# Gate and up products of both items side by side in one pass of an expert loop

## The chip, the cores and the metric

The kernel runs on one core of a Trainium2 chip. The time is what the device takes for one execution, in microseconds (us): median of three runs before the change 329.46, from 329.03 to 329.47.

Engines by the names of the profile: PE is TensorE (PEld its weight loads), DVE is VectorE, ACT is ScalarE, POOL is GpSimd, SP is SyncE, which here only issues DMAs. Each runs its own program in order; they meet at semaphores.

## The reference

One block of a vision transformer on 16 images of 96x96 pixels, 576 tokens of width 192. The last part, a mixture of experts, is what the change is about:

```python
h = tok(x)                                    # patches, convolution, positions
h = h + attn(layernorm(h))                    # 12 heads, fake quantization
xs = layernorm(h).reshape(-1, 192)            # 576 tokens
sig = sigmoid(xs @ Wg.T)                      # 128 experts
topk_idx = top_k(sig + e_bias, 6)             # 6 experts for each token
w = sig[topk_idx] / sum * 2.5
for each expert e:                            # rows xb: the tokens that chose e
    g, u = split(xb @ W_gate_up[e])           # 192 -> 2 x 464
    routed[rows] += (silu(g) * u) @ W_down[e] * w
shared = silu(xs @ Wsg) * (xs @ Wsu) @ Wsd
return h + routed + shared
```

All of it is float32 outside the attention's quantized part.

## The kernel before

The first 130 us are patches and attention. To some 180 us follow the router and the shared expert; the experts are then sorted by how many tokens chose them, and a loop over **passes** does the routed part. There are 13 passes, 12 of them in a loop whose count is a register (`more`), and one behind it.

A pass has two **items** of 128 rows each. The upper item (0) is the first 128 rows of a large expert. The lower item (1) is the next 64 rows of the same expert (`REST`) and the 64 rows of a small one. So a pass needs the weights of two experts: `b_gu` and `b_d` (gate and up, down of the large one, `RING` = 2 buffers) and `s_gu` and `s_d` (the small one, one buffer each).

An item goes through these steps, each with its function:
- GpSimd copies its row numbers to `at` (`take`, L525) and gathers the rows `xt` with an indirect DMA (`rows_of_item`, L530)
- TensorE turns them (`turn_x`, L1070), ScalarE copies them out of PSUM to `xT` (`turned_rows`, L761)
- TensorE multiplies by gate and up. The 192 input columns are 128 and 64: the 128 are a full-height matmul, the 64 of gate and of up lie in two halves of the array and run together. `upper_product` (L1102 to L1108) does so with 128 output columns, `lower_product` (L1113 to L1121) with two halves of 64 output columns, one for each expert
- ScalarE takes silu of the gate (`gated`, L769); VectorE multiplies by the up half and by the token's weight (`product`, L1541)
- TensorE turns the result in four parts (`turn_inner`, L1126), VectorE copies it to `innerT` (`turned_inner`, L1545)
- TensorE does the down product (`upper_down`, L1136; `lower_down`, L1142 and L1143), counted by `yy_done`; VectorE copies it to `yrow` (`out_of`, L1549)
- GpSimd adds `yrow` to the sums in HBM with an accumulating indirect DMA (`add_upper` L535, `add_lower` L540)

Beside that each pass prepares row lists of a later pass: VectorE builds `one_hot` (L1505, L1510), TensorE multiplies it by row numbers (`ids`, L1064), VectorE writes `rows_at` (L1515 to L1521).

In the array, a **form** is how a matmul divides it: 128x128, two halves of 64 rows (64x128), two halves of 64 columns (128x64), or four quarters (64x64).

The order of TensorE in a turn of the loop is: turn_inner(0), lower_product, turn_x(0) of the next pass, upper_down, turn_inner(1), upper_product of the next pass, turn_x(1), ids, lower_down. All of it, with the waits, is written out by hand. `silu_g`, `inner`, `innerT` and `xT` have one buffer for both items; the gate goes to PSUM bank 0, the up half to bank 1.

SyncE issues the loads of weights in this loop, which the change does not touch:

```python
with sp.Fori(0, more) as i:
    done = sp.snap(i + 1)
    sp.wait_ge(u_done[1], done)
    load_small_gu(small)                      # L395, small_gu_loaded
    sp.wait_ge(big_gu_loaded, 16 * (i + 2))
    load_big_gu(big, slot)                    # L385
    sp.wait_ge(yy_done, 2 * (i + 1))
    load_small_d(small)                       # L399
    sp.wait_ge(big_d_loaded, 16 * (i + 2))
    load_big_d(big, slot)                     # L390
```

Ahead of it stand one load of s_gu and of s_d and two of b_gu and of b_d.

Of the kernel before, what the change touches and what calls it, by code (L numbers as in the profile page):

```python
# [11 lines left out]
ALU = mybir.AluOpType  # L12
# [36 lines left out]
THIRDS = 3 * INNER  # L49
DOWN_PARTS = 4  # L50
# [82 lines left out]
def vit_tower(nc, patches, conv_w, conv_b, pos_table, w_in, w_out, w_gate, e_bias,  # L133
# [7 lines left out]
    with ExitStack() as ctx:  # L141
# [316 lines left out]
        def _(pool):  # L458
# [84 lines left out]
            for n in range(STEPS):  # L543
# [9 lines left out]
                if n == ROWS_STEP:  # L553

                    pool.wait_ge(z_stored, 16)
                    pool.wait_ge(z_dummy, 16)
                    pool.wait_ge(w_stored, 16)
                    pool.wait_ge(xt_zeroed, 1)
                    pool.wait_ge(listed, 1)
                    for j in range(2):  # L560
                        take(j, 0, 1)
                        rows_of_item(j)
# [5 lines left out]
            for j in range(2):  # L568
# [3 lines left out]
                take(j, 1, 2)  # L572
# [3 lines left out]
            with pool.Fori(0, more) as i:  # L576
# [6 lines left out]
                for j in range(2):  # L583

                    pool.wait_ge(listed, after)
# [37 lines left out]
        def _(act):  # L623
# [135 lines left out]
            def turned_rows(j):  # L759

                act.activation(xT[:, :, :], ps[:, 4, 0:2 * ROWS].rearrange("p (a c) -> p a c", a=2), ACT.Copy).then_inc(xT_ready[j], 1)  # L761
# [5 lines left out]
            def gated(j):  # L767

                act.activation(silu_g[:], ps[:, 0, 0:INNER], ACT.Silu).then_inc(silu_ready[j], 1)  # L769
# [33 lines left out]
            act.wait_ge(g_done[0], 1)  # L803
            gated(0)
# [3 lines left out]
            note_lower(big, small)  # L808
            shared_rows(STEPS - 1)

            with act.Fori(0, more) as i:
                now = act.snap(i + 1)
                soon = act.snap(i + 2)

                act.wait_ge(g_done[1], now)
# [5 lines left out]
                act.wait_ge(xT_done[0], soon)  # L821
                turned_rows(0)
                big, small = expert(i + 1), expert(i + (RANKS + 1))
                act.wait_ge(x_loaded[0], 16 * soon)
                act.sem_inc(act_passed, 1)
                note_upper(big)

                act.wait_ge(g_done[0], soon)
                act.wait_ge(inner_ready[1], now)
                gated(0)  # L830
                act.wait_ge(xT_done[1], soon)
                turned_rows(1)
                act.wait_ge(x_loaded[1], 16 * soon)
                act.sem_inc(act_passed, 1)
# [12 lines left out]
        def _(pe):  # L847
# [252 lines left out]
            def upper_product(slot, now):  # L1100

                pe.matmul(ps[:, 0, 0:INNER], xT[:, 0, :], big_upper(slot, 0), start=True, stop=False)  # L1102
                pe.wait_ge(b_low_ready, now)
                pe.sem_inc(pe_passed, 1)
# [568 lines left out]
```

## Time and profile before

| | |
|---|---|
| median of three runs | 329.46 us |
| the profiled execution: own time, span | 329.48 us, 327.6 us |
| TensorE busy, share of the span | 254.0 us, 78% |
| VectorE, ScalarE, GpSimd busy | 172.0, 108.5, 131.0 us |
| chain of waits: TensorE, VectorE, issue, DMA, GpSimd | 62%, 15%, 7%, 5%, 5% |
| moved by the DMA engines | 45.96 MB |

The span goes from the first to the last instruction of the profiled execution; the own time is what the device reported for it. The expert loop runs from 181 to 304 us. In rows of a timeline, the first number is the start in us from the start of the span, the second the time from the start of the first to the end of the last instruction of the row. The end of a matmul is modelled and reaches past the start of the next; the distance from start to start is what a step takes. An x4 is four instructions, and a float32 matmul shows as two.

### The profile page before, as it was taken

What the parts mean: (1) busy time and instruction counts of PE and PEld (TensorE: products, weight loads), DVE (VectorE), ACT (ScalarE), POOL (GpSimd) and SP (SyncE); (2) the same over time, 40 slices, a digit from 0 to 9 for tenths busy, and PEclk for the clock granted to TensorE, in tenths of its full rate; (3) what the DMA queues carried; (4) which work ended last, traced back from release to release, by engine and by line L of the source; (5) the groups of instructions that cost most, each with busy time, mean ns of one, the idle gap of its engine ahead of it and who ended that gap; (6) DMA issues with size and microseconds to landing.
All of it is one profiled execution on the core that took longest, in us unless ns stands there. A gap on an engine that the chain in (4) does not pass through costs nothing.

```text
span 327.6 us, 5723 instructions
## 1 busy us (share of the span) xinstructions
PE 254.0 (78%) x1639; PEld 151.1 (46%) x1639; DVE 172.0 (53%) x423; ACT 108.5 (33%) x239; POOL 131.0 (40%) x154
## 2 busy tenths in 40 slices
PE   4998951030728639999999999999999999999800
PEld 1784631030615414466557554645556455565500
DVE  0066489935635886763500456554556555656414
ACT  0044359823344423434325231332313223133100
POOL 8100000290300040225523266666666666666540
PEclk9999985555556978999999999999999999999985
DMA  7940000000000014302920378998889878778435
GB/s 246 316 171 0 1 0 1 0 2 0 0 0 2 0 41 129 95 0 51 367 74 12 134 212 270 277 280 239 261 253 283 273 237 248 244 252 282 119 76 166
DMA packets 20107, 45.96 MB, mean 140 GB/s; under 512 B 3751, under 2 KB 10292, under 8 KB 20094
## 3 DMA queue, kind: packets, MB, share of 16 engines
q1 hardware_dynamic: 13392, 38.27, 34.6%
q0 software_dynamic: 6032, 7.01, 9.5%
q10 hardware_dynamic: 670, 0.53, 0.6%
q8 instruction: 6, 0.10, 0.1%
q14 instruction: 7, 0.06, 0.1%
HBM read 42.83 MB, written 5.43 MB: 147 GB/s over the span
## 4 chain that ended last, share of the span: by engine, by line
PE 62%; DVE 15%; issue 7%; DMA 5%; POOL 5%; ACT 3%; SPq 1%; ACTq 0%; POOLq 0%; DVEq 0%
PE ps L1142 5%; PE ps L861 4%; PE ps L1136 4%; PE ps L1126 4%; PE ps L1106 4%; PE ps L1108 4%; PE ps L1113 3%; PE ps L1120 3%; PE ps L1116 3%; PE ps L1027 3%; PE ps L1102 3%; PE ps L891 2%; PE ps L995 2%; PE ps L1070 2%; PE ps L991 2%
## 5 line engine op out<-in xcount | busy, mean ns | idle before, releaser
L530 POOL DMA_INDIRECT xt<-z_rows,at x28 | 36.7, 1309 | 21.0 <-POOL at L525 20.2
L769 ACT ACTIVATE silu_g<-ps 128x464 f32<-128x464 f32 x26 | 14.5, 558 | 66.9 <-PE ps L1118 45.2
L474 POOL PARTITION_ALL_REDUCE gm<-am x10 | 4.6, 464 | 79.0 <-DVE am L1432 13.8
L1541 DVE SCALAR_TENSOR_TENSOR inner<-ps,cur,silu_g 128x464 f32<-128x464 f32 x26 | 18.2, 701 | 32.4 <-PE ps L1108 20.2
L1549 DVE COPY yrow<-ps 128x192 f32<-128x192 f32 x26 | 9.3, 358 | 31.9 <-DMA sums_low<-yrow,at 12.9
L525 POOL COPY at<-rows_at 128x1 int32 (+1 forms) x54 | 21.3, 395 | 11.7 <-ACT cur L777 9.4
L535 POOL DMA_INDIRECT sums_up<-yrow,at x13 | 20.9, 1606 | 11.0 <-ACT cur L782 5.9
L540 POOL DMA_INDIRECT sums_low<-yrow,at x13 | 20.8, 1598 | 10.5 <-POOL at L525 10.1
L851 PE MATMUL ps<-idle 128*128 128x512 bf16 x61 | 18.6, 468 | 8.2 <-DVEq L1435 7.0
L518 POOL TENSOR_TENSOR sh_i<-sh_g,sh_u 128x464 f32<-128x464 f32 x9 | 10.5, 1170 | 35.4 <-ACT sh_u L744 25.1
L1505 DVE TENSOR_TENSOR one_hot<-place,slot_b 96x1152 bf16<-96x1152 bf16 x15 | 20.2, 1348 | 1.7 <-issue 1.7
L1545 DVE COPY innerT<-ps 116x512 f32<-116x512 f32 x26 | 17.9, 690 | 4.5 <-PE ps L1126 3.5
L1142 PE MATMUL ps<-b_d,innerT 116*64 x104 | 19.7, 332 | 0.8 <-DVE innerT L1545 0.8
L1143 PE MATMUL ps<-s_d,innerT 116*64 116x192 f32 x104 | 19.7, 332 | 0.0
L1136 PE MATMUL ps<-b_d,innerT 116*128 x104 | 19.2, 327 | 0.0
L913 PE MATMUL ps<-ident_b,v_rep 96*108 96x96 bf16 x32 | 3.2, 293 | 19.9 <-POOL v_rep L486 19.9
L861 PE MATMUL ps<-cw,xp 128*96 128x192 f32 x72 | 15.1, 366 | 3.7 <-DMA xp<-in_patches 3.7
L1136 PEld LDWEIGHTS ps<-b_d,innerT 116*128 116x128 f32 x104 | 16.6, 190 | 0.7 <-issue 0.7
L1126 PE MATMUL ps<-cst,inner 128*116 128x128 f32 x104 | 16.3, 279 | 0.0
L861 PEld LDWEIGHTS ps<-cw,xp 128*96 128x96 f32 x72 | 12.6, 182 | 6.4 <-issue 6.1
L851 PEld LDWEIGHTS ps<-idle 128*128 128x128 bf16 x61 | 6.8, 116 | 17.9 <-DVEq L1435 7.3
L1142 PEld LDWEIGHTS ps<-b_d,innerT 116*64 116x64 f32 x104 | 13.2, 136 | 2.6 <-issue 1.0
(256 smaller groups left out, 602.2 us busy)
## 6 DMA issues: line engine op xcount, KB each, us to landing
b_gu<-in_w_gate_up SPq DMA_DIRECT2D x14, 696.0 KB
s_gu<-in_w_gate_up SPq DMA_DIRECT2D x13, 696.0 KB, 4.6
b_d<-in_w_down SPq DMA_DIRECT2D x14, 384.0 KB
s_d<-in_w_down SPq DMA_DIRECT2D x13, 384.0 KB, 3.3
xp<-in_patches SPq DMA_DIRECT2D x6, 288.0 KB, 9.4
sh_gu<-in_ws_gu SPq DMA_DIRECT2D x2, 696.0 KB, 11.0
sums_low<-zrow POOLq DMA_DIRECT2D x1, 1008.0 KB
sh_d<-in_ws_down SPq DMA_DIRECT2D x2, 384.0 KB, 12.7
```

The lines of the kernel that those rows point to most:

```text
L525: pool.tensor_copy(at[:, j:j + 1], rows_at[:, bass.ds(column, 1), which:which + 1].rearrange("p a b -> p (a b)")).then_inc(at_ready[j], 1)
L530: pool.indirect_dma_start(xt[:, j, :], None, z_rows[:, :], bass.IndirectOffsetOnAxis(at[:, j:j + 1], 0), bounds_check=last_x, oob_is_err=F ...
L535: pool.indirect_dma_start(sums_up[:, :], bass.IndirectOffsetOnAxis(at[:, 2:3], 0), yrow[:, 0, :], None, bounds_check=last_up, oob_is_err=F ...
L540: pool.indirect_dma_start(sums_low[:, :], bass.IndirectOffsetOnAxis(at[:, 3:4], 0), yrow[:, 1, :], None, bounds_check=last_low, oob_is_err ...
L851: pe.matmul(ps[:, bank, :], idle[:, 0:128], idle[:, :], start=True, stop=True)
L861: pe.matmul(dst, xp[:, t, c, :], cw[:, c, :], start=(c == 0), stop=False)
L1126: mm = pe.transpose(ps[0:DOWN_ROWS, 2, c * ROWS:(c + 1) * ROWS], inner[:, c * DOWN_ROWS:(c + 1) * DOWN_ROWS], ident)
L1136: mm = pe.matmul(ps[:, 3, 0:D], innerT[:, c, :], big_down(slot, c), start=(c == 0), stop=(c == DOWN_PARTS - 1))
L1142: pe.matmul(ps[0:REST, 3, 0:D], innerT[:, c, 0:REST], big_down(slot, c), start=(c == 0), stop=(c == DOWN_PARTS - 1))
L1143: mm = pe.matmul(ps[REST:ROWS, 3, 0:D], innerT[:, c, REST:ROWS], s_d[0:DOWN_ROWS, c, :], start=(c == 0), stop=(c == DOWN_PARTS - 1))
L1505: dve.tensor_tensor(one_hot[:, :, 0:CAP], place[:, :, bass.ds(big, 1)].to_broadcast([TT, NT, CAP]), slot_b[:, :].unsqueeze(1).to_broadcast ...
L1541: dve.scalar_tensor_tensor(inner[:], ps[:, 1, 0:INNER], cur[:, j:j + 1], silu_g[:], ALU.mult, ALU.mult).then_inc(inner_ready[j], 1)
```

## The change

TensorE's order in a turn becomes: turn_x(0) of the next pass, ids, turn_inner(0), `upper_first` (the full-height gate and up matmuls of the next pass's upper item), upper_down, turn_x(1), turn_inner(1), `upper_last` (its 64-row parts), lower_product **of the next pass**, lower_down. The prologue does the products of both items of pass 0; the pass behind the loop has no product left. In `lower_product` the 64-row parts come first, then the full-height ones.

`silu_g`, `inner`, `innerT` and `xT` get a buffer for each item, and gate and up of the two items four PSUM banks (0, 5 and 1, 7). ScalarE's and VectorE's programs follow the new order: both gates are taken at the end of a turn, and both products after them. The copies `take` go from GpSimd to VectorE, GpSimd waits for `at_ready`. Behind the loop add_upper no longer waits for the last `lower_added`. On VectorE the one-hot lists are built one pass further ahead, with the first pair in the prologue.

```diff
...
+GATE_BANKS, UP_BANKS = (0, 5), (1, 7)
...
-        xT = moe("xT", [128, 2, ROWS])
-        silu_g = moe("silu_g", [ROWS, INNER])
-        inner = moe("inner", [ROWS, INNER])
-        innerT = moe("innerT", [DOWN_ROWS, DOWN_PARTS, ROWS])
+        xT = moe("xT", [128, 2, 2, ROWS])
+        silu_g = moe("silu_g", [ROWS, 2, INNER])
+        inner = moe("inner", [ROWS, 2, INNER])
+        innerT = moe("innerT", [DOWN_ROWS, 2, DOWN_PARTS, ROWS])
...
-            def take(j, column, turn):
-
-                which = (0, 1, 0, 2)[j]
-                pool.tensor_copy(at[:, j:j + 1], rows_at[:, bass.ds(column, 1), which:which + 1].rearrange("p a b -> p (a b)")).then_inc(at_ready[j], 1)
-                pool.wait_ge(at_ready[j], turn)
-
...
-                    pool.wait_ge(listed, after)
+                    pool.wait_ge(at_ready[j], after)
                     pool.wait_ge(x_loaded[j], landed_x)
                     pool.wait_ge(xT_done[j], soon)
                     pool.wait_ge(noted[j], soon)
-                    pool.sem_inc(pool_passed, 1)
-                    take(j, soon, after)
                     pool.sem_inc(pool_passed, 1)
                     rows_of_item(j)
                     if j == 0:
                         pool.wait_ge(upper_added, landed)
                         pool.sem_inc(pool_passed, 1)
-                        take(2, i, now)
+                        pool.wait_ge(at_ready[2], now)
                         pool.wait_ge(y_ready[0], now)
                         pool.sem_inc(pool_passed, 1)
                         add_upper()
                     else:
                         pool.wait_ge(lower_added, landed)
                         pool.sem_inc(pool_passed, 1)
-                        take(3, i, now)
+                        pool.wait_ge(at_ready[3], now)
...
             pool.wait_ge(upper_added, 16 * passes)
             pool.sem_inc(pool_passed, 1)
-            take(2, more, passes)
-            pool.wait_ge(lower_added, 16 * passes)
-            pool.sem_inc(pool_passed, 1)
-            take(3, more, passes)
+            pool.wait_ge(at_ready[2], passes)
             pool.wait_ge(y_ready[0], passes)
             pool.sem_inc(pool_passed, 1)
             add_upper()
+            pool.wait_ge(lower_added, 16 * passes)
+            pool.sem_inc(pool_passed, 1)
+            pool.wait_ge(at_ready[3], passes)
             pool.wait_ge(y_ready[1], passes + 1)
             pool.sem_inc(pool_passed, 1)
...
                 act.wait_ge(g_done[1], now)
-                act.wait_ge(inner_ready[0], now)
-                gated(1)
-                act.wait_ge(big_gu_loaded, 16 * soon)
...
                 note_lower(big, small)
-
-            act.wait_ge(g_done[1], passes)
-            act.wait_ge(inner_ready[0], passes)
-            gated(1)
+                act.wait_ge(g_done[0], soon)
+                gated(0)
+                act.wait_ge(g_done[1], soon)
+                gated(1)
...
+            def upper_first(slot):
+
                 for up in range(2):
+                    pe.matmul(ps[:, (GATE_BANKS, UP_BANKS)[up][0], 0:INNER], xT[:, 0, 0, :], big_upper(slot, up), start=True, stop=False)
+
+            def upper_last():
+
+                for up in range(2):
+                    mm = pe.matmul(ps[:, (GATE_BANKS, UP_BANKS)[up][0], 0:INNER], xT[lower_d(up), 0, 1, :], b_low[lower_d(up), :], start=False, stop=True)
+                    mm.then_inc((g_done, u_done)[up][0], 1)
...
+                banks = [GATE_BANKS[1], UP_BANKS[1]]
                 for up in range(2):
+                    pe.matmul(ps[some[0], banks[up], 0:INNER], xT[lower_d(up), 1, 1, some[0]], b_low[lower_d(up), :], start=True, stop=False)
                 for up in range(2):
+                    pe.matmul(ps[some[1], banks[up], 0:INNER], xT[lower_d(up), 1, 1, some[1]], s_gu[lower_d(up), 2 * INNER:THIRDS], start=True, stop=False)
+                for up in range(2):
+                    pe.matmul(ps[some[0], banks[up], 0:INNER], xT[:, 1, 0, some[0]], big_upper(slot, up), start=False, stop=True)
+                    mm = pe.matmul(ps[some[1], banks[up], 0:INNER], xT[:, 1, 0, some[1]], s_gu[:, up * INNER:(up + 1) * INNER], start=False, stop=True)
+                    mm.then_inc((g_done, u_done)[up][1], 1)
...
-                lower_product(slot)
+            pe.wait_ge(small_gu_loaded, 16)
+            pe.wait_ge(xT_ready[1], 1)
+            lower_product(0)
...
-                rest_and_small(slot, now)
                 pe.wait_ge(x_loaded[0], 16 * soon)
+                pe.wait_ge(xT_ready[1], now)
+                pe.sem_inc(pe_passed, 1)
                 turn_x(0)
-                down_of_upper(slot, now)
-                pe.wait_ge(inner_ready[1], now)
-                turn_inner(1)
-
-                pe.wait_ge(big_gu_loaded, 16 * soon)
-                pe.wait_ge(xT_ready[0], soon)
-                pe.wait_ge(silu_ready[1], now)
-                upper_product(other, soon)
-                pe.wait_ge(x_loaded[1], 16 * soon)
-                turn_x(1)
                 pe.wait_ge(one_hot_ready, 2 * i + 8)
                 pe.wait_ge(listed, i + 3)
                 pe.sem_inc(pe_passed, 1)
                 ids()
+                pe.wait_ge(inner_ready[0], now)
+                pe.sem_inc(pe_passed, 1)
+                turn_inner(0)
+
+                pe.wait_ge(big_gu_loaded, 16 * soon)
+                pe.wait_ge(xT_ready[0], soon)
+                pe.wait_ge(silu_ready[0], now)
+                pe.sem_inc(pe_passed, 1)
+                upper_first(other)
+                down_of_upper(slot, now)
+                pe.wait_ge(x_loaded[1], 16 * soon)
+                pe.sem_inc(pe_passed, 1)
+                turn_x(1)
+                pe.wait_ge(inner_ready[1], now)
+                pe.sem_inc(pe_passed, 1)
+                turn_inner(1)
+
+                pe.wait_ge(b_low_ready, soon)
+                pe.sem_inc(pe_passed, 1)
+                upper_last()
+                pe.wait_ge(small_gu_loaded, 16 * soon)
+                pe.wait_ge(xT_ready[1], soon)
+                pe.wait_ge(silu_ready[1], now)
+                pe.sem_inc(pe_passed, 1)
+                lower_product(other)
                 down_of_lower(slot, now)
...
+            def take(j, column):
+
+                which = (0, 1, 0, 2)[j]
+                dve.tensor_copy(at[:, j:j + 1], rows_at[:, bass.ds(column, 1), which:which + 1].rearrange("p a b -> p (a b)")).then_inc(at_ready[j], 1)
+
...
+                dve.wait_ge(listed, i + 3)
+                dve.wait_ge(x_loaded[0], 16 * soon)
+                take(0, soon)
+                dve.wait_ge(iT_done[0], now)
+                turned_inner(0)
+                hot_of_small(expert(i + (RANKS + AHEAD + 1)))
+                big_ahead = expert(i + (AHEAD + 1))
+                dve.wait_ge(upper_added, 16 * now)
+                take(2, i)
+                dve.wait_ge(yy_done, 2 * i + 1)
+                out_of(0)
+                dve.wait_ge(iT_done[1], now)
+                turned_inner(1)
+                dve.wait_ge(x_loaded[1], 16 * soon)
+                take(1, soon)
+                hot_of_big(big_ahead)
+                for j in range(2):
+                    product_of(j, soon)
                 dve.wait_ge(lower_added, 16 * now)
+                take(3, i)
                 dve.wait_ge(yy_done, 2 * i + 2)
                 out_of(1)
...
```

## Rows read from the trace of the kernel before

**Rows 1.** Busy time in one pass: engines' busy us, TensorE's clock, DMA share, GB/s.
```profile
core 0: us, PE busy (x) PEld busy (x) DVE busy (x) ACT busy (x) POOL busy (x), PEclk, DMA share, GB/s
237.90:248.10 10.20, 10.20 (x74) 5.57 (x73) 5.80 (x11) 2.96 (x8) 6.89 (x9) 1.00 0.85 261
```

**Rows 2.** Timeline of TensorE in one pass: start, time, line, tiles, form, count.
```profile
237.93 0.60 PE L1126 MATMUL ps<-cst,inner 128*116 128x128 f32 x4
238.37 0.94 PE L1102 MATMUL ps<-b_gu,xT 128*128 x2
239.24 1.05 PE L1106 MATMUL ps<-b_low,xT 64*128 64x464 f32 x4
240.22 1.04 PE L1108 MATMUL ps<-b_gu,xT 128*128 x2
241.10 0.38 PE L1070 MATMUL ps<-cst,xt 128*128 128x128 f32 x2
241.32 0.45 PE L1064 MATMUL ps<-ids_b,one_hot 96*128 96x3 bf16 x12
241.70 0.38 PE L1142 MATMUL ps<-b_d,innerT 116*64 x1
...
243.15 0.65 PE L1126 MATMUL ps<-cst,inner 128*116 128x128 f32 x4
243.73 0.60 PE L1113 MATMUL ps<-b_gu,xT 128*64 x1
...
244.66 0.61 PE L1116 MATMUL ps<-b_low,xT 64*64 64x464 f32 x2
...
245.60 0.60 PE L1120 MATMUL ps<-b_gu,xT 128*64 x1
...
246.53 0.44 PE L1070 MATMUL ps<-cst,xt 128*128 128x128 f32 x2
246.81 1.47 PE L1136 MATMUL ps<-b_d,innerT 116*128 x8
248.11 0.60 PE L1126 MATMUL ps<-cst,inner 128*116 128x128 f32 x4
```

**Rows 3.** Timeline of SyncE in the same pass.
```profile
243.44 0.34 SPq L399 DMA_DIRECT2D s_d<-in_w_down  x1
244.11 0.34 SPq L390 DMA_DIRECT2D b_d<-in_w_down  x1
246.80 0.34 SPq L395 DMA_DIRECT2D s_gu<-in_w_gate_up  x1
247.47 0.34 SPq L385 DMA_DIRECT2D b_gu<-in_w_gate_up  x1
```

**Rows 4.** Waits of SyncE from 196 to 300 us: total, times, longest.
```profile
SPq L399 <- PE ps L1143: 56.0, 10, 5.9
SPq L395 <- PE ps L1121: 3.8, 10, 0.4
```

**Rows 5.** The s_gu loads of L395, 180 to 300 us: issue to landing.
```profile
DMA to landing us min/median/max: 3.8/4.6/6.2
```

**Rows 6.** Timeline of GpSimd: one gather, its idle time after the copy.
```profile
245.12 1.06 POOL L530 DMA_INDIRECT xt<-z_rows,at  x1 [0.80 <-POOL at L525]
```

**Rows 7.** Timeline of TensorE, start of the loop.
```profile
181.39 0.65 PE L1126 MATMUL ps<-cst,inner 128*116 128x128 f32 x4
```

**Rows 8.** The end: timelines of TensorE and VectorE, the chain of waits, SyncE.
```profile
310.45 0.35 PE L1142 MATMUL ps<-b_d,innerT 116*64 x1 [0.83 <-DVE innerT L1545]
...
312.01 0.36 DVE L1549 COPY yrow<-ps 128x192 f32<-128x192 f32 x1 [1.66 <-PE ps L1143]
...
308.32 2.76 DMA sums_low<-yrow,at
...
317.26 0.94 SPq L437 DMA_DIRECT2D last<-sums_low  x2
```

**Rows 9.** An idle stretch of TensorE, and the stretch after it with its clock.
```profile
46.29 1.43 PE L901 MATMUL ps<-k_blk,q_q 96*64 96x216 bf16 x16 [2.55 <-DVE q_q L1323]
...
46.70:50.00 3.30, 2.04 (x24) 1.64 (x22) 3.30 (x6) 0.69 (x3) 0.00 (x0) 0.50 0.00 0
```

More of the change, by code:

```diff
@@ L571, in _ @@
                 pool.wait_ge(noted[j], 1)
-                take(j, 1, 2)
+                pool.wait_ge(at_ready[j], 2)
                 rows_of_item(j)
@@ L813, in _ @@
                 soon = act.snap(i + 2)
+                big, small = expert(i + 1), expert(i + (RANKS + 1))
+                act.wait_ge(xT_done[0], soon)
+                turned_rows(0)
+                act.wait_ge(x_loaded[0], 16 * soon)
+                act.wait_ge(inner_ready[0], now)
+                act.sem_inc(act_passed, 1)
+                note_upper(big)
+                act.wait_ge(big_gu_loaded, 16 * soon)
                 act.wait_ge(g_done[1], now)
-                act.wait_ge(inner_ready[0], now)
-                gated(1)
-                act.wait_ge(big_gu_loaded, 16 * soon)
                 act.sem_inc(act_passed, 1)
                 lower_rows((i + 1) % RING)
[L821 to L830, printed above, removed]
                 act.wait_ge(xT_done[1], soon)
@@ L1119, in lower_product @@
-                mm.then_inc(g_done[1], 1)
-                pe.matmul(ps[some[0], 1, 0:INNER], xT[:, 0, some[0]], big_upper(slot, 1), start=False, stop=True)
-                pe.matmul(ps[some[1], 1, 0:INNER], xT[:, 0, some[1]], s_gu[:, INNER:2 * INNER], start=False, stop=True).then_inc(u_done[1], 1)
+                    pe.matmul(ps[some[1], banks[up], 0:INNER], xT[lower_d(up), 1, 1, some[1]], s_gu[lower_d(up), 2 * INNER:THIRDS], start=True, stop=False)
[3 more added lines that the diff above has]
+                    mm.then_inc((g_done, u_done)[up][1], 1)
@@ L1135, in upper_down @@
                 for c in range(DOWN_PARTS):
-                    mm = pe.matmul(ps[:, 3, 0:D], innerT[:, c, :], big_down(slot, c), start=(c == 0), stop=(c == DOWN_PARTS - 1))
+                    mm = pe.matmul(ps[:, 3, 0:D], innerT[:, 0, c, :], big_down(slot, c), start=(c == 0), stop=(c == DOWN_PARTS - 1))
                 mm.then_inc(yy_done, 1)
@@ L1539, in product, with product_of @@
             def product(j):
-                dve.scalar_tensor_tensor(inner[:], ps[:, 1, 0:INNER], cur[:, j:j + 1], silu_g[:], ALU.mult, ALU.mult).then_inc(inner_ready[j], 1)
+                dve.scalar_tensor_tensor(inner[:, j, :], ps[:, UP_BANKS[j], 0:INNER], cur[:, j:j + 1], silu_g[:, j, :], ALU.mult, ALU.mult).then_inc(inner_ready[j], 1)
             def turned_inner(j):
-                dve.tensor_copy(innerT[:, :, :], ps[0:DOWN_ROWS, 2, 0:DOWN_PARTS * ROWS].rearrange("p (a c) -> p a c", c=ROWS)).then_inc(iT_ready[j], 1)
+                dve.tensor_copy(innerT[:, j, :, :], ps[0:DOWN_ROWS, 2, 0:DOWN_PARTS * ROWS].rearrange("p (a c) -> p a c", c=ROWS)).then_inc(iT_ready[j], 1)
             def out_of(j):
                 dve.tensor_copy(yrow[:, j, :], ps[:, 3, 0:D]).then_inc(y_ready[j], 1)
-            dve.wait_ge(u_done[0], 1)
-            dve.wait_ge(silu_ready[0], 1)
-            dve.wait_ge(noted[0], 1)
-            product(0)
+            hot_of_big(expert(AHEAD))
+            hot_of_small(expert(RANKS + AHEAD))
+            def product_of(j, turn):
+                dve.wait_ge(u_done[j], turn)
+                dve.wait_ge(silu_ready[j], turn)
+                dve.wait_ge(noted[j], turn)
+                product(j)
+            dve.wait_ge(listed, AHEAD)
+            for j in range(2):
+                dve.wait_ge(x_loaded[j], 16)
+                take(j, 1)
+            for j in range(2):
+                product_of(j, 1)
             dve.wait_ge(sh_y_ready, SHARED_TILES + 1)
@@ L1577, in _ @@
                 turned_inner(1)
+                dve.wait_ge(x_loaded[1], 16 * soon)
+                take(1, soon)
                 hot_of_big(big_ahead)
-                dve.wait_ge(u_done[0], soon)
-                dve.wait_ge(silu_ready[0], soon)
-                dve.wait_ge(noted[0], soon)
-                product(0)
-                dve.wait_ge(ids_done, i + 4)
-                found_rows()
-                dve.wait_ge(found_ready, i + 4)
-                list_rows(i + AHEAD)
+                for j in range(2):
+                    product_of(j, soon)
                 dve.wait_ge(lower_added, 16 * now)
+                take(3, i)
                 dve.wait_ge(yy_done, 2 * i + 2)
@@ L1592, in _ @@
             turned_inner(0)
-            dve.wait_ge(u_done[1], passes)
-            dve.wait_ge(silu_ready[1], passes)
-            dve.wait_ge(noted[1], passes)
-            product(1)
             dve.wait_ge(upper_added, 16 * passes)
+            take(2, more)
             dve.wait_ge(yy_done, 2 * more + 1)
@@ L1602, in _ @@
             dve.wait_ge(lower_added, 16 * passes)
+            take(3, more)
             dve.wait_ge(yy_done, 2 * passes)
```

66 lines of the change are left out of this document (28 added, 38 removed).

## The prediction

> **What bounds the kernel now.** I read four views: the busy shares by pass, the timeline of TensorE in one pass, the issues and waits of SyncE, and the end of the run. The busy shares come first. In a pass of the expert loop TensorE is busy 10.20 of 10.20 us at full clock, VectorE 5.80, GpSimd 6.89, and the DMA engines 0.85 [rows 1]. So a pass lasts as long as TensorE's list. The timeline shows that list twice over: `turn_inner(0)` starts at 237.93 and again at 248.11, 10.18 us apart, and nothing in between waits [rows 2]. There are 13 passes, 12 of them in the loop.
>
> The same rows show what a change of array form costs. A matmul of 464 columns is two pieces. A pair that follows its own form takes 0.77 to 0.78 (0.94 less what hangs over the end, or 1.55 for two). The gaps from start to start are larger around a change: L1102 0.87, L1106 (64 rows) 0.98, L1108 0.88, L1113 0.93, L1116 0.94, L1120 0.93 [rows 2]. That is 0.15 to 0.20 for each of eight changes.
>
> Then SyncE, whose program is not touched. In a pass it issues s_d at 243.44, b_d at 244.11, s_gu at 246.80 and b_gu at 247.47 [rows 3]. It waits in two places: 5.6 us a pass for the end of the lower item's down product (`yy_done`), and 0.38 for `u_done[1]` [rows 4]. From the start of `lower_down`, 241.70, to the s_d issue are 1.74 us [rows 2, 3]. An s_gu takes 3.8 to 6.2 us from issue to landing, median 4.6 [rows 5]. Today none of that is on the path: the s_gu issued at 246.80 is used by the next pass's L1114, at 243.73 + 10.18 = 253.91, 7.1 us later.
>
> **The change part by part.**
>
> *Array forms.* Four changes remain: into `upper_last`, into the 64x64 part, into the 128x64 part, and back at `turn_x(0)`. `lower_down` now follows the same form. From the rows, start to start: turn_x(0) 0.28, ids 0.31 (0.38 less the change behind it), turn_inner(0) 0.44, upper_first 1.55, upper_down 1.30, turn_x(1) 0.22, turn_inner(1) 0.53 (0.44 and the drain ahead of a change), upper_last 0.98: 5.61 together. Then lower_product 0.94 + 1.60 = 2.54 and lower_down 1.40 [rows 2]. The sum is 9.55 us, 0.63 less than today. This is what TensorE would need if it waited for nothing.
>
> *Row numbers copied by VectorE.* Four copies a pass leave GpSimd. There each stands for 0.2 us and for the 0.80 us that GpSimd then sits before its DMA instruction [rows 6]. No copy of this size on VectorE is in the rows; I bound it by 0 (overlapped with its neighbour) and by GpSimd's 0.2, and take 0.2. VectorE goes from 5.8 to 6.6 us in a pass of at least 9.55, so neither engine is near the bound and the gain on GpSimd buys nothing. Were this cover gone, the copy ahead of `turned_inner(0)` would delay upper_down by at most 0.2.
>
> *`lower_product` one pass ahead, and the load that it needs.* This is the step that decides. In pass i of the loop TensorE now multiplies item i+1 and waits for `small_gu_loaded` at 16(i+2); before it waited for 16(i+1). The prologue of SyncE loads one s_gu, and its loop adds one in each turn, so the product in turn i needs the s_gu that SyncE issues in its own turn i. SyncE gets there only after the end of its turn i-1, and that turn waits for `yy_done` of `lower_down` in TensorE's turn i-1. The wait for `u_done[1]` is then long satisfied, but it stands behind the other one in the same queue. What is queued behind `yy_done` is s_d, b_d and then s_gu; who waits for s_gu is lower_product, and behind it lower_down. That closes a ring, and one pass is one time round it:
> - lower_down's start to the s_d issue: 1.74, less 0.05 because no form changes there: 1.69 [rows 2, 3]
> - s_d to b_d: 0.67; b_d to s_gu: 2.69 less the 0.38 waited for `u_done[1]`: 2.31 [rows 3, 4]. These 2.3 us are the loop's turn and its register loads, and stay.
> - s_gu to landing: at least 3.8, at most 6.2; I take the median, 4.6, because b_d stands nearly as far ahead of it as now [rows 5]
> - release of TensorE 0.1, lower_product 2.5 [rows 2]
>
> The sum is 11.87 us, against 9.55 for TensorE's own list: TensorE stands still for about 2.3 us in each turn, ahead of lower_product. Eleven turns (1 to 11) go round the ring; turn 0 does not, its s_gu being issued as soon as the prologue's lower_product is done. The 0.63 us of the array forms are hidden under the stall.
>
> The Trainium skill (DMA: Bandwidth & Descriptors, Anatomy of one DMA — SWDGE (gpsimd) path) puts a transfer at a fixed 2.0 us and its bytes at 436 GB/s. By that, an s_gu (696 KB) would land in 3.6 us, the ring would be an estimated 10.9 and the total about 335. The shortest of this case's rows, 3.8, is already above it, with b_gu issued 0.67 behind.
>
> *Both ends.* The loop of TensorE started at 181.39 [rows 7]; the prologue gains lower_product, so now at 183.8 (2.54 less 0.1 for a change that goes). The first lower_down starts at 183.8 + 5.61 + 2.54 = 191.9. The eleventh ring ends at 191.9 + 11 x 11.87 = 322.5, the start of the loop's last lower_down. From there: 1.45 to turn_inner(0), which is now exposed to VectorE (0.60 and 0.83 idle), 1.30 upper_down, 1.43 again, and 1.56 to the last `out_of`, 0.36: 7.5 [rows 2, 8]. The last add starts 0.8 later and lands 2.8 after that, 11.1; SyncE then reads sums_low back, and from that issue, 317.26, to the end of the span are 10.3 [rows 6, 8]. So the end is 21.4 behind: 322.5 + 21.4 = 343.9 us of span. The profiled execution took 329.48 with a span of 327.6, so 1.9 lies around it: 345.8, to be set against 329.48, which is within 0.02 of the median of 329.46.
>
> **The rivals.**
>
> *TensorE sets the pass (faster).* If the s_gu were in time, a pass would be 9.55: 191.9 + 11 x 9.55 + 21.4 + 1.9 = 320.3. For it: TensorE has no idle time today, and 0.63 us a pass really goes. Against it: the load would have to land within 4.6 - 2.3 = 2.3 us of its issue, and no s_gu of 12 did under 3.8. The total equals today's at a ring of 10.39, a landing in 3.1 us; from there on the change is slower.
>
> *The load lands late in every pass.* Moved next to b_d and to the gathers, the s_gu may see what the slowest one saw, 6.2: 11 x 1.6 = 17.6 more, 363. Against it: the busy share of the DMA engines falls when the same bytes have 11.9 us instead of 10.2.
>
> *The clock falls in the stall.* After an idle stretch of 2.55 us ahead of L901 the granted clock was at 0.50, that is 1.2 GHz, in the stretch that follows, and the stall forecast here is about as long [rows 9]. TensorE's part of the ring is lower_product (2.5) and the 1.5 us of lower_down to its end. At half clock in every turn that is 4.0 x 11 = 44 us more, 390; a fall in one turn of four gives 357. The Trainium skill (TensorE: Matmul & The Clock Gate, Why this matters for your kernels) names idle gaps between bursts of matmuls as what returns the clock to its lower level. By that rule this kernel, which has no such gap in its loop now, gets one in each pass. Against it: gaps under 1 us at full clock did no harm, as before the last L1142 [rows 8], and 2.3 is a little under 2.55.
>
> **How the numbers follow.** The ring at 3.8 to 5.3 us of landing, with the clock mostly up: 0.74, and 337 to 354 with 346 as its value. Late loads in every pass: 0.06, about 363. The clock falling often: 0.15, 355 to 390. TensorE's own list: 0.04, about 320. Something between, near no change: 0.01. A measurement of this kernel tells about 0.2% from no change. So faster 0.04, same 0.01, slower 0.95. The range leaves out the faster case and the upper part of the clock's: 337 to 364.
>
> **What would show it.** TensorE's timeline has an idle stretch of about 2.3 us ahead of the first matmul of lower_product in each turn but the first, put down to the DMA of s_gu; the period from turn to turn is near 11.9. SyncE's wait at L399 stays, and the wait at L395 is gone: s_gu follows b_d by 2.3 us. Start to start, lower_down to turn_x(0) is 1.40 and the 128x64 part takes 1.60; if these are as before, the part on array forms is wrong. GpSimd shows no copy between its DMA instructions. A period of 9.6 without idle time would refute the ring; a period near 11.9 with a landing of 3.8 or 5.5 would only mis-size it; a granted clock under 1.00 in the loop would bring in the rival.

## The result, and the profile after

The changed kernel took 376.09 us (median of four runs, 373.64 to 379.17); the kernel before, on the same chip, 329.25 (328.67 to 329.47). The ratio is 1.143, 95% interval 1.133 to 1.153: slower by 47 us, where 16 were forecast and the range ended at 364. The profiled execution took 379.17 us, the longest of the four, with a span of 377.2, and all sums below are against that one.

From the page of the changed kernel: busy time, two lines of the span in 40 slices (TensorE's busy tenths, its granted clock), the chain of waits by engine and by line, the costliest group that waits for a load, and the loads of s_gu.

```profile
PE 270.0 (72%) x1639; PEld 159.2 (42%) x1639; DVE 179.1 (47%) x479; ACT 107.8 (29%) x239; POOL 111.8 (30%) x100
...
PE   4998710325482999999995977976958868787830
...
PEclk8999955555586799999998969889869889699685
...
PE 45%; DMA 20%; DVE 12%; issue 9%; SPq 6%; ACT 3%; POOL 3%; ACTq 0%; POOLq 0%; DVEq 0%
...
L1107 PE MATMUL ps<-b_low,xT 64*64 64x464 f32 x52 | 19.0, 813 | 32.4 <-DMA s_gu<-in_w_gate_up 32.4
...
s_gu<-in_w_gate_up SPq DMA_DIRECT2D x13, 696.0 KB, 5.4
```

DMA, 5% of the chain before, is 20% of it. L1107 is the first matmul of `lower_product`, and the whole 32.4 us ahead of it are put down to s_gu. The second thing to see is in the clock's line: from its 22nd digit on, at 198 us, where the loop runs, there are digits of 6 and 8 between the nines; one such digit covers 9.4 us, so it mixes both levels of the clock.

The waits of TensorE and of SyncE from 196 to 345 us (total, times, longest); the second answers to [rows 4], and the wait for `u_done[1]` is gone:

```profile
PE ps L1107 <- DMA s_gu<-in_w_gate_up: 29.8, 10, 4.4
```
```profile
SPq L400 <- PE ps L1135: 103.2, 10, 12.1
```

One turn, from the start of `lower_down` to its next start: the timeline of TensorE, then the DMA issues of SyncE (answering to [rows 2] and [rows 3]).

```profile
312.16 0.33 PE L1134 MATMUL ps<-b_d,innerT 116*64 x1
...
313.56 0.44 PE L1061 MATMUL ps<-cst,xt 128*128 128x128 f32 x2
313.84 0.45 PE L1055 MATMUL ps<-ids_b,one_hot 96*128 96x3 bf16 x12
314.15 0.63 PE L1118 MATMUL ps<-cst,inner 128*116 128x128 f32 x4
314.76 1.82 PE L1094 MATMUL ps<-b_gu,xT 128*128 x4
316.42 1.47 PE L1128 MATMUL ps<-b_d,innerT 116*128 x8
317.72 0.38 PE L1061 MATMUL ps<-cst,xt 128*128 128x128 f32 x2
317.94 0.60 PE L1118 MATMUL ps<-cst,inner 128*116 128x128 f32 x4
318.47 1.05 PE L1099 MATMUL ps<-b_low,xT 64*128 64x464 f32 x4
322.98 1.04 PE L1107 MATMUL ps<-b_low,xT 64*64 64x464 f32 x2 [3.47 <-DMA s_gu<-in_w_gate_up]
...
324.74 1.03 PE L1111 MATMUL ps<-b_gu,xT 128*64 x1
```
```profile
313.86 0.34 SPq L400 DMA_DIRECT2D s_d<-in_w_down  x1
314.52 0.34 SPq L391 DMA_DIRECT2D b_d<-in_w_down  x1
316.79 0.34 SPq L396 DMA_DIRECT2D s_gu<-in_w_gate_up  x1
```

The ring stands there as forecast: s_d 1.70 behind `lower_down`, s_gu 2.93 behind s_d, and TensorE idle until s_gu is there, here 6.06 us after its issue. But `lower_product` then takes 4.90 us and not 2.5. Stretches of this and the next turn (columns as in [rows 1]) say why:

```profile
312.16:327.88 15.72, 12.25 (x74) 6.29 (x72) 6.16 (x15) 2.90 (x8) 5.26 (x4) 0.80 0.52 162
319.50:322.98 3.48, 0.02 (x2) 0.03 (x1) 1.70 (x2) 0.56 (x1) 2.22 (x2) 0.78 1.00 363
322.98:327.88 4.90, 4.90 (x16) 1.31 (x18) 0.00 (x0) 0.56 (x1) 0.00 (x0) 0.50 0.11 21
327.88:339.51 11.63, 10.06 (x74) 5.97 (x72) 6.16 (x15) 2.90 (x8) 5.26 (x4) 0.98 0.67 211
```

In the stall (second row) the granted clock goes from 1.00 down to a mean of 0.78, and the whole lower_product (third row) runs at 0.50, 1.2 GHz. In the next turn (fourth row) s_gu landed after 4.11 us and the stall was 1.57; the clock stayed up through lower_product, and that period is 11.63, next to the 11.87 of the prediction. It is the only one of eleven turns like that. In the other ten the stall was 2.30 to 4.45 us and the clock fell.

The eleven periods add up to 354.32 - 193.48 = 160.84 us, 14.62 each, 2.75 above the forecast: landings of 5.45 on average for 4.6 (0.85), lower_product 4.22 for 2.54 (1.68), 0.14 between the start of lower_down and the s_d issue where the clock came back late, and 0.08 in small differences.

### The profile page after: what moved, and what is told of

Read it like the earlier page. It is cut to its first block, busy times and chain, and to the rows that moved or that the text cites. A ratio compares the mean times of both kernels' runs of the same rounds, so it can differ in the third digit from the quotient of the medians.

```text
span 377.2 us, 5709 instructions
## 1 busy us (share of the span) xinstructions
PE 270.0 (72%) x1639; PEld 159.2 (42%) x1639; DVE 179.1 (47%) x479; ACT 107.8 (29%) x239; POOL 111.8 (30%) x100
## 4 chain that ended last, share of the span: by engine, by line
PE 45%; DMA 20%; DVE 12%; issue 9%; SPq 6%; ACT 3%; POOL 3%; ACTq 0%; POOLq 0%; DVEq 0%
DMA s_gu<-in_w_gate_up 16%; PE ps L1111 9%; PE ps L1107 5%; PE ps L1134 5%; PE ps L852 3%; SPq L382 3%; PE ps L1018 3%; DMA pos<-in_pos_table 3%; PE ps L842 2%; PE ps L882 2%; PE ps L986 2%; PE ps L982 2%; PE ps L985 2%; PE ps L1007 1%; SPq L391 1%
## 5 line engine op out<-in xcount | busy, mean ns | idle before, releaser
L1107 PE MATMUL ps<-b_low,xT 64*64 64x464 f32 x52 | 19.0, 813 | 32.4 <-DMA s_gu<-in_w_gate_up 32.4
L1111 PE MATMUL ps<-b_gu,xT 128*64 (+1 forms) x52 | 35.6, 828 | 0.0
L1112 PE MATMUL ps<-s_gu,xT 128*64 128x464 f32 x52 | 35.6, 828 | 0.0
L525 POOL DMA_INDIRECT xt<-z_rows,at x28 | 30.3, 1081 | 17.6 <-issue 7.8
L475 POOL PARTITION_ALL_REDUCE gm<-am x10 | 4.6, 464 | 79.3 <-DVE am L1438 13.8
L754 ACT ACTIVATE xT<-ps 128x256 f32<-128x256 f32 x26 | 10.0, 383 | 62.1 <-PE ps L1061 62.1
L1094 PE MATMUL ps<-b_gu,xT 128*128 (+1 forms) x52 | 23.5, 575 | 0.3 <-issue 0.3
L1134 PE MATMUL ps<-b_d,innerT 116*64 x104 | 21.2, 351 | 0.8 <-DVE innerT L1560 0.8
L1134 PEld LDWEIGHTS ps<-b_d,innerT 116*64 116x64 f32 x104 | 16.0, 155 | 13.1 <-issue 10.8
L1107 PEld LDWEIGHTS ps<-b_low,xT 64*64 64x64 f32 x52 | 3.4, 163 | 41.3 <-issue 41.3
L1111 PEld LDWEIGHTS ps<-b_gu,xT 128*64 128x64 f32 x52 | 8.6, 192 | 26.8 <-issue 26.8
```

The lines of the kernel that those rows point to most:

```text
L525: pool.indirect_dma_start(xt[:, j, :], None, z_rows[:, :], bass.IndirectOffsetOnAxis(at[:, j:j + 1], 0), bounds_check=last_x, oob_is_err=F ...
L1094: pe.matmul(ps[:, (GATE_BANKS, UP_BANKS)[up][0], 0:INNER], xT[:, 0, 0, :], big_upper(slot, up), start=True, stop=False)
L1107: pe.matmul(ps[some[0], banks[up], 0:INNER], xT[lower_d(up), 1, 1, some[0]], b_low[lower_d(up), :], start=True, stop=False)
L1111: pe.matmul(ps[some[0], banks[up], 0:INNER], xT[:, 1, 0, some[0]], big_upper(slot, up), start=False, stop=True)
L1112: mm = pe.matmul(ps[some[1], banks[up], 0:INNER], xT[:, 1, 0, some[1]], s_gu[:, up * INNER:(up + 1) * INNER], start=False, stop=True)
L1134: pe.matmul(ps[0:REST, 3, 0:D], innerT[:, 1, c, 0:REST], big_down(slot, c), start=(c == 0), stop=(c == DOWN_PARTS - 1))
```

## The experiments

The theory: two things were added to a rightly drawn ring, the clock that falls in TensorE's stall and a landing of s_gu longer than its median before. The rival: something else holds TensorE or the load, and the clock merely shows it. Each ratio is against the kernel before on the same chip. Line numbers move from kernel to kernel, so the text names the function beside them.

**The ring opened: `e1_loads_turned`.** SyncE's loop is turned by half a turn, so that s_gu no longer stands behind `yy_done`:

```diff
+            sp.wait_ge(u_done[1], 1)
...
+            load_small_gu(expert(RANKS + 1))
...
+            load_big_gu(expert(2), 0)
...
-            with sp.Fori(0, more) as i:
+            with sp.Fori(1, more) as i:
...
+                small_dn, big_dn = expert(i + RANKS), expert(i + 1)
...
-                sp.wait_ge(yy_done, 2 * (i + 1))
...
+                sp.wait_ge(yy_done, 2 * i)
...
+                load_small_d(small_dn)
...
+                load_big_d(big_dn, (i + 1) % RING)
...
+            sp.wait_ge(yy_done, 2 * more)
...
+            load_small_d(expert(more + RANKS))
...
+            load_big_d(expert(more + 1), (more + 1) % RING)
```

> The changed kernel with SyncE's loop turned by half a step: s_gu and b_gu are issued behind u_done[1] of the product that now stands at the end of a turn, and s_d, b_d behind yy_done come after them; same loads, same counts, same buffers. If the ring (lower_down's end, s_d, b_d, s_gu, lower_product) is what costs the time, it opens: no idle stretch ahead of lower_product, clock 1.00 in the loop, a period of about 9.55 us and about 320 us in all. Rival: the DMA engines can't bring the weights any faster; then TensorE still waits for s_gu, the period stays at 12 or more and the time above 345 us.

Measured: 326.53 us against 330.93, ratio 0.986 (0.980 to 0.992). No idle time of TensorE in the loop, clock 1.00, and a period of 9.79; s_gu waits for `u_done[1]` now (L1125 is the last matmul of lower_product here), not for the down product:

```profile
243.92:253.71 9.79, 9.79 (x75) 5.82 (x73) 6.16 (x15) 2.89 (x8) 5.26 (x5) 1.00 0.85 275
```
```profile
SPq L396 <- PE ps L1125: 41.5, 10, 4.2
```

So the order of SyncE's queue is the whole of the loss, and TensorE's own list is 0.24 us longer than the 9.55 of the prediction. Of the 6.7 us that the profiled execution took above 320.3, 2.7 are that; 3.0 lie ahead of the first lower_down of the loop (194.93 for 191.9) and 1.1 behind the last. This version takes less than both kernels, 1.4% less than the one before.

**The clock alone: `e2_busy_in_stall`.** The changed kernel, with spare matmuls where it would stand still:

```diff
                 upper_last()
+                for _ in range(12):
+                    pe.matmul(ps[:, 6, 8:512], idle[:, 0:128], idle[:, 8:512], start=True, stop=True)
                 pe.wait_ge(small_gu_loaded, 16 * soon)
```

> The changed kernel with 12 spare matmuls of 504 columns (bf16, about 0.21 us each, 2.5 us in all) on unused columns of bank 6, just ahead of the wait for s_gu. The ring stays. If the clock falling in the idle stretch is worth what the periods say (14.6 measured, less lower_product 4.2 in place of 2.5, and 0.2 of lower_down), the granted clock stays at 1.00, lower_product takes 2.5 to 2.6, the period is about 12.7 and the time about 355 us. Rival: the clock is only a companion and what is long is the landing of s_gu; then the time stays at 370 to 378.

Measured: 365.58 us, ratio 1.105 (1.098 to 1.112). More work, less time: the clock is 1.00 in every turn and lower_product takes 2.55 every time. A turn whose load is early lasts 12.44, which is what the list with the spare work needs, another with a landing of 6.57 us 13.89:

```profile
212.22:224.66 12.44, 12.44 (x86) 6.91 (x84) 6.16 (x15) 2.90 (x8) 5.26 (x4) 1.00 0.72 218
276.91:290.80 13.89, 12.52 (x87) 6.93 (x84) 6.16 (x15) 2.90 (x8) 5.27 (x4) 1.00 0.60 187
```

The mean period is 13.08, against 14.62. The clock is thus a cause of its own, worth at least 1.5 us a turn. Expected were 12.7 and 355 us. The period came out longer because the landings averaged 5.58, and because in turns with an early load the spare work itself sets 12.44. It also runs in turn 0, which had no stall to fill: the first lower_down starts at 197.63 and not at 193.48.

**The landing alone: `e3_short_s_gu`.** In the loop only `s_gu[:, 2 * INNER:THIRDS]` is loaded, 232 of 696 KB, so the small experts' products are wrong; all waits stay.

> The changed kernel, but in the loop only the last third of the columns of s_gu (232 of 696 KB) is loaded; its first two thirds keep the weights of the first pass, so the small experts' products are not the reference's. If the landing of s_gu is on the ring, a landing shorter by 1.4 us or more (464 KB at 338 GB/s) takes that much off every period: landing 3.3 to 4.0, stall 1 to 1.7 us, and with a stall this short the clock stays at 1.00 in most turns: period about 11, 335 to 342 us. Rival: the landing is set by what else the DMA engines carry (b_gu right behind it), and is 5 or more with a third of the bytes: above 365.

Measured: 338.56 us, ratio 1.023 (1.014 to 1.033), as expected; the landing was 2.9 in the median, below what was expected, and 3.3 on average. The waits of TensorE from 196 to 300 us (L1111 is the first matmul of lower_product here):

```profile
PE ps L1111 <- DMA s_gu<-in_w_gate_up: 7.5, 9, 2.2
```

The mean period is 10.86. The clock fell in one turn only, after its longest idle stretch, 2.23 us.

**The copies of row numbers: `e4_turned_takes_pool` and `e5_before_takes_vector`.** The first is e1 with `take` given back to GpSimd; the second the kernel before with the change's `take` on VectorE and nothing else. From the diff of the second:

```diff
-                    pool.wait_ge(listed, after)
+                    pool.wait_ge(at_ready[j], after)
...
-                    take(j, soon, after)
...
                 turned_inner(0)
+                dve.wait_ge(listed, i + 3)
+                dve.wait_ge(x_loaded[0], 16 * soon)
+                take(0, soon)
```

> As e1_loads_turned, but the row numbers are copied by GpSimd again, as before the change. GpSimd needs 10.1 us a pass in the trace of before (2.6, 2.8, 2.6 and 2.1 us from one indirect DMA to the next), more than TensorE's new 9.55. If so, GpSimd sets the pass: period 10.1 to 10.2 and 326 to 328 us, and the copies' move is worth 6 us once the ring is open. Rival (the copies were never near the path): same time as e1, about 320.

> The kernel before, in its own order of work, with one part of the change alone: VectorE copies the row numbers and GpSimd only waits for them. In the kernel with the SyncE loop turned half a step, giving the copies back to GpSimd cost 16.0 us (342.6 against 326.5 us), because the chain gather, row numbers, gather then went past TensorE's own list. Theory A: the copies are worth something only where TensorE's list is shorter than GpSimd's chain. In the kernel before TensorE's list is 10.18 us a pass and GpSimd's idle ahead of a gather is .80 [rows 6], so it waits too: 0 to -1 us, 328 to 331. Theory B (rival): the copies held GpSimd on the path in the kernel before too, and their removal is worth most of what was measured there, 10 us or more: 316 to 321. Theory C: VectorE's own order puts the copies behind work that ends late, so that the gathers start later: slower by 2 us or more.

Measured: e4 342.56 us, ratio 1.036 (1.028 to 1.044), far off what was expected. e5 329.66, ratio 0.998 (0.994 to 1.001): no difference. In e4 every second turn waits for the gathered rows and lasts 12.0 to 13.8, the others 9.8; one turn of each kind, and the waits of TensorE at turn_x from 196 to 300 us:

```profile
203.09:215.24 12.15, 9.98 (x75) 5.78 (x72) 5.71 (x11) 2.90 (x8) 8.03 (x11) 1.00 0.81 233
215.24:225.07 9.83, 9.83 (x75) 5.82 (x72) 5.71 (x11) 2.89 (x8) 6.13 (x8) 1.00 0.78 262
```
```profile
PE ps L1082 <- DMA xt<-z_rows,at: 8.6, 4, 2.3
```

GpSimd is busy for 6 to 9 us of a turn and still late: its program is a chain of waits, and with its own copies each of its four DMA instructions stands behind a copy and, where it waits for nothing longer, 0.8 us of idle time. In the turns of more than 13 us the granted clock fell as well, after idle stretches of 2.06, 2.11 and 2.26 us; these turns are 1.5 to 1.8 longer than the other late ones. Why only every second turn is late is not shown. The same edit is worth nothing in the order before and 16 us in the new order with the ring open.

e5 shows one thing more. It has s_gu at its old place, and its landings were (180 to 400 us; before, [rows 5]):

```profile
DMA to landing us min/median/max: 4.0/5.3/7.1
```

That is as long as in the changed kernel, 4.1/5.3/6.7. So a landing of 5.3 does not need TensorE's new order. e5 does share the copies' move with the changed kernel, so that move is a rival. Under e1's order of loads it made no such difference: 4.6 on average with the copies on GpSimd (e4), 4.4 with them on VectorE (e1). The likelier reading is that one execution has 4.6 and another 5.3, but with one trace of each kernel it is not shown.

**What is in the window of s_gu: `e7_few_rows_gathered`, `e8_few_rows_added`, `e9_b_gu_held`.** The changed kernel with gathers of 16 of 128 rows; with adds of 16 of 128 rows (both leave out work, so their outputs are wrong); and with b_gu issued only once s_gu has landed:

```diff
# e7
-                    rows_of_item(j)
+                    few_rows_of_item(j)
# e8
-                        add_upper()
+                        few_added_upper()
# e9
                 load_small_gu(small)
+                sp.wait_ge(small_gu_loaded, 16 * (i + 2))
```

> The changed kernel, with one thing left out: inside the loop each gather fetches 16 of its 128 rows (the other rows of x keep what the first gathers left, so the experts' products are not the reference's). All waits and all loads of weights stay. Theory A: s_gu landed 5.45 us after its issue and not 4.6 because the gathers' packets (queue q0) share the DMA engines with it: the landing falls to 4.4 to 4.8, the stall of lower_product by about .8, and with it the falls of the clock become fewer; the mean period falls from 14.6 to 11.9 to 13.2 us, the kernel to 345 to 360. Theory B (rival): the landing is long because of what s_gu has ahead of it on its own queue (s_d and b_d) or because of the adds: landing 5.2 to 5.6 as now, period 14 to 15, 370 to 378.

> The changed kernel, with one thing left out: inside the loop each add to the sums in DRAM takes 16 of its 128 rows (most experts' outputs are missing from the sums, so the output is not the reference's). Gathers, waits and loads of weights stay. With few rows gathered the landing of s_gu stayed at 5.6 us, so the gathers are not what lengthens it. Theory A: the adds are: in that run GpSimd's queue was still busy for .2 to 1.5 us in the window of s_gu. Without most of the adds' rows s_gu lands in 4.4 to 4.9 us, mean period 12 to 13.5, 347 to 362 us. Theory B (rival): the other loads of SyncE's own queue lengthen it (b_d, issued 2.3 us ahead of s_gu, and b_gu right behind it): landing 5.2 to 5.7 as now, 368 to 380 us.

> The changed kernel with one edit: SyncE waits for s_gu to land before it issues b_gu (in the changed kernel b_gu is issued right behind s_gu and its packets move in the same window: some 1.5 MB of the queue for a load of .36 or .7 MB). The work is whole. Theory B: b_gu's packets take turns with s_gu's on the same DMA engines, and without them s_gu lands in 3.6 to 4.4 us: lower_product starts 1 to 1.8 us earlier, mean period 11.5 to 13, 340 to 356 us, if b_gu (needed some 4.5 us after s_gu landed) is not late itself. Theory A (the adds): landing 5.2 to 5.7 as now, 372 to 382 us. Theory C: b_gu becomes late: idle time ahead of upper_first on b_gu, 1 to 2 us a turn, which gives back what s_gu gains.

Measured: e7 379.12 us, ratio 1.149 (1.137 to 1.160); e8 363.69 (the profiled one) and 356.16, for which there is no ratio; e9 371.88, ratio 1.124 (1.112 to 1.135). The landings, in that order:

```profile
DMA to landing us min/median/max: 4.0/5.4/7.0
```
```profile
DMA to landing us min/median/max: 3.9/4.2/7.0
```
```profile
DMA to landing us min/median/max: 3.8/4.8/7.0
```

The gathers are not it: the mean over eleven turns is 5.62. With b_gu held it is 5.22, with few rows added 4.88, and there 3.9 to 4.3 in seven turns. But the kernel before has a mean of 4.8 over the same eleven loads with every row added. An average of 4.8 thus occurs without either edit, and that the adds or b_gu lengthen the landing is not shown. In four turns of e8 s_gu still took 5.5 to 7.05. What sets the landing stays open. In e9 TensorE waited for b_gu in one turn only, 0.77 us.

Two of these runs add something on the clock. It fell after stalls shorter than any in the changed kernel: 1.94 us in e7, 1.76 in e8. Here is the first matmul of lower_product, then the stretch of lower_product, of e7 and of e8:

```profile
352.55 0.79 PE L1112 MATMUL ps<-b_low,xT 64*64 64x464 f32 x2 [1.94 <-DMA s_gu<-in_w_gate_up]
...
352.55:356.74 4.19, 4.19 (x16) 1.11 (x18) 0.00 (x0) 0.56 (x1) 0.43 (x1) 0.59 0.28 68
```
```profile
229.94 0.62 PE L1117 MATMUL ps<-b_low,xT 64*64 64x464 f32 x2 [1.76 <-DMA s_gu<-in_w_gate_up]
...
229.94:234.13 4.19, 4.19 (x17) 1.19 (x18) 0.00 (x0) 0.56 (x1) 0.48 (x1) 0.59 0.40 146
```

**The missing 0.24 us: `e6_turned_ids_first` and `e10_turned_x_early`.** In e1 `turn_inner(0)` took 0.56 for 0.44 and `upper_first` 1.66 for 1.55. Both runs are e1 with one more edit: e6 puts `ids()` ahead of `turn_x(0)`; e10 puts `turn_x(0)` of the next pass ahead of `lower_down`:

```diff
                 lower_product(other)
+                pe.wait_ge(x_loaded[0], 16 * i + 48)
+                pe.wait_ge(xT_ready[1], soon)
...
+                turn_x(0)
                 down_of_lower(slot, now)
```

> The kernel with the SyncE loop turned half a step (326.5 us, period 9.79), and in it one more edit: TensorE makes the products for the row numbers (ids, bfloat16) ahead of turn_x(0) and not between turn_x(0) and turn_inner(0). The sum of its own list was 9.55, and the .24 that it was short lay in turn_inner(0) (.56 against .44) and upper_first (1.66 against 1.55), right behind ids. Theory A: the .24 belong to the change from bfloat16 to 4-byte weights right ahead of turn_inner(0), or to a wait for what ids holds up, and go away: period 9.55, 323.5 to 325. Theory B: they belong to the pair turn_inner(0) and upper_first by themselves (rows of 116 against 128, weights loaded late), whatever is ahead: period 9.75 to 9.85, 326 to 327. Theory C: ids waits for VectorE's masks or lists when it comes .28 earlier: a gap ahead of ids, 327 to 330.

> The kernel with the SyncE loop turned half a step (period 9.79, 326.5 us), with turn_x(0) of the next turn issued ahead of lower_down and not behind it. From the start of turn_x(0) to the start of upper_first it was 1.15 us there, and 1.13 us with ids ahead of turn_x(0), though the work between was .28+.31+.44 in the one and .25+.44 in the other: what decides is turn_x(0) (.44), ScalarE's copy of it (.385), and .3 to the first product; and the first product behind that wait takes .65 and not .55. Theory A: with lower_down (1.40) behind turn_x(0) the copy is long done when upper_first comes: turn_inner(0) .44, upper_first 1.55, period 9.55 to 9.60, 323.5 to 325 us. Theory B: the gathered rows are not there 1.4 us earlier (they landed .8 us after the start of lower_down in one turn of that run, 1 us before it in most): a wait of 0 to .8 us ahead of turn_x(0), period 9.6 to 10.2, 325 to 331 us. Theory C: the .24 are not this wait: 9.75 to 9.85, 326 to 327.

Measured: e6 330.22 us against 330.54, ratio 1.001 (0.997 to 1.005), period 10.09; e10 329.92 against 331.06, ratio 0.998 (0.994 to 1.003), period 9.85 to 9.89 but for one turn of 10.43 that waited for gathered rows. So both are slower than e1, and none of e6's three theories was right. The timeline of TensorE in e6 (ids, turn_x, turn_inner, upper_first), and the copy that ScalarE makes of turn_x's result:

```profile
264.40 0.46 PE L1068 MATMUL ps<-ids_b,one_hot 96*128 96x3 bf16 x12
264.72 0.42 PE L1074 MATMUL ps<-cst,xt 128*128 128x128 f32 x2
264.97 0.60 PE L1131 MATMUL ps<-cst,inner 128*116 128x128 f32 x4
265.85 1.82 PE L1107 MATMUL ps<-b_gu,xT 128*128 x4 [0.28 <-issue]
```
```profile
265.17 0.38 ACT L767 ACTIVATE xT<-ps 128x256 f32<-128x256 f32 x1 [2.18 <-PE ps L1074]
```

From turn_x(0) to upper_first are 1.13 us in e6 and 1.15 in e1, though the work between differs by 0.3: upper_first waits for `xT_ready[0]`. The idle row says "issue", not the copy, since the copy had ended 0.3 before. With the wait out of the way, e10 (timeline of TensorE: the last part of lower_product, turn_x, turn_inner, upper_first, upper_down):

```profile
253.24 0.55 PE L1124 MATMUL ps<-b_gu,xT 128*64 x1
...
253.73 0.44 PE L1074 MATMUL ps<-cst,xt 128*128 128x128 f32 x2
...
255.87 0.63 PE L1131 MATMUL ps<-cst,inner 128*116 128x128 f32 x4
256.33 1.72 PE L1107 MATMUL ps<-b_gu,xT 128*128 x4
257.89 0.83 PE L1141 MATMUL ps<-b_d,innerT 116*128 x4
```

turn_inner(0) is at 0.46 and upper_first at 1.56: the wait was the cause. But turn_x(0) now stands between two 64-column products, and those changes of form cost 0.10 ahead of it (0.49 from start to start and not 0.39), 0.09 in it and 0.05 behind. What the wait gave back, 0.20, went into array forms again.

## Why the prediction was wrong, point by point

**Array forms: the changes of form right, one wait left out.** In the turn above lower_down takes 1.40, turn_x(0) 0.28, ids 0.31, upper_down 1.30, turn_x(1) 0.22, turn_inner(1) 0.53, and e1's period is 9.79 for 9.55. The miss is the term "turn_inner(0) 0.44, upper_first 1.55": a wait for ScalarE's copy lies between them, which the old order covered with other products. So 0.39 us a pass go and not 0.63. "0.15 to 0.20 for each of eight changes" was also read too narrowly: 0.87 and 0.88 against 0.77 to 0.78 are 0.10, so the rows say 0.10 to 0.20.

**Row numbers copied by VectorE: right in the number, wrong in the reason.** The copy takes 0.14 to 0.15 us, GpSimd shows none, nothing was gained. But "neither engine is near the bound" was argued from busy time; e4 shows GpSimd late in every second turn, of 12.0 to 13.8 us, though busy for only 7.9 to 8.8 of them.

**The ring: right in its form and in all fixed terms.** lower_down to s_d was 1.69 or 1.70 at full clock (1.69), s_d to s_gu 2.93 to 2.96 (0.67 + 2.31) but for 3.34 in the first round, and e1 removed it by one queue's order. "TensorE sets the pass" is refuted for this kernel, and worth 326.5 and not 320.3 where it is true.

**The landing, 4.6: the first term mis-sized.** 5.45 on average, 0.85 x 11 = 9.4 us. A sum over eleven turns adds up means, and 4.6 was a median of one execution whose mean was 4.7. The range's own upper end, 5.3, was below the mean measured. "The load lands late in every pass" was no rival apart: two turns were beyond 6.2 and two below 4.9.

**The clock in the stall: the step that failed.** The main sum had it at nothing; it was given a chance of 0.15, and the stall of 2.3 us was called "a little under" the 2.55 of [rows 9]. A ring whose load takes 4.1 to 6.7 us does not give a stall of 2.3 but one of 1.57 to 4.45, and the clock fell in ten turns of eleven. Nor did 2.3 itself lie on the safe side: it fell after 2.30 here, after 1.94 in e7 and after 1.76 in e8. One row at 2.55 with the clock down says nothing of shorter stretches. It cost 1.68 a turn in lower_product and 0.14 in lower_down, 20 us in eleven turns, the larger part of the miss. And the two misses feed each other, as a late load is also what lengthens the stall. The rival's price was wrong the other way: 4.0 us a turn, when lower_down was back at full clock in most turns and the loss was 1.82. The Trainium skill's rule (TensorE: Matmul & The Clock Gate, Why this matters for your kernels), that idle gaps between bursts bring the lower clock back, is what the trace shows: granted clock 0.50 behind the stall, 1.00 throughout where e2 filled it.

The prediction's estimate from the Trainium skill (DMA: Bandwidth & Descriptors, Anatomy of one DMA — SWDGE (gpsimd) path), 3.6 us for the load, was below every landing of the changed kernel. That section is on transfers issued by GpSimd, and s_gu is issued by SyncE.

**Both ends: 3.1 us short.** The first lower_down started at 193.48 for 191.9. From the last one to the end were 22.9 for 21.4, 0.6 of it because lower_down began at half clock; the read of sums_low came 12.8 behind it for 11.1. With 2.75 x 11 = 30.3 from the periods, that is the 33.4 us between 345.8 and 379.17.

## What to carry to other kernels

When a product moves ahead of a load's other uses, walk the issuing queue's program from its last wait to the load: here the order of four loads in SyncE's loop decided between 326 and 376 us. Where the sum leaves TensorE standing, price the stall over the whole spread of the landing and not at the median, and the work behind it at half clock as well. An engine that is two thirds busy can still be late: follow its chain of waits round one turn before saying that taking work off it buys nothing.

## What the runs showed of the hardware

- Idle stretches of TensorE in or behind which the granted clock fell to 0.50: 1.76 us (e8), 1.94 (e7), 2.01, 2.08 and two of 2.25 (e9), 2.06, 2.11 and 2.26 (e4), 2.23 (e3), 2.30 to 4.45 (changed kernel). It stayed at 1.00 after 1.57 (changed kernel), 1.71 (e3), 1.72 (e8), 1.75 (e7), 1.81 and 2.08 (e2), 2.05 and 2.17 (e4). From 1.76 to 2.17 us both happened, so the length of the stretch alone does not decide.
- Twelve spare bfloat16 matmuls a turn, whose results nobody uses, made the changed kernel faster: 1.105 of the kernel before and not 1.143.
- A load of 696 KB issued at the same point of a turn landed after 4.1 to 6.7 us within one execution, and its median was 4.6 in the kernel before and 5.3 in e5, which has the same loads at the same places.
